# GpSimd's second residual add ahead of the power of the second layer norm, in an adaLN transformer block

## The edit

In each step GpSimd runs `x[s-2] += r2_row` (128 x 512) before `rstd2 = ve2 ** -0.5` of tile s - 1 (128 x 1), not after it. Both keep the semaphores that they wait for and set.

```diff
--- before.py
+++ after.py
@@ -1176,15 +1176,15 @@
                         pool.wait_ge(r1_step, R1_DONE)
                         xt = x_sb[:, t, :]
                         pool.tensor_tensor(xt, xt, r1_row[:], ALU.add).then_inc(r1_added, 1)
-                    t = s - 1
-                    if has(t):
-                        pool.wait_ge(ve2_made, t + 1)
-                        pool.tensor_tensor(rstd2[:], ve2[:], minus_half[:, 0:1], ALU.pow).then_inc(rstd2_made, 1)
                     t = s + R2
                     if has(t):
                         pool.wait_ge(n2_made, t + 1)
                         xt = x_sb[:, t, :]
                         pool.tensor_tensor(xt, xt, r2_row[:], ALU.add).then_inc(r2_added, 1)
+                    t = s - 1
+                    if has(t):
+                        pool.wait_ge(ve2_made, t + 1)
+                        pool.tensor_tensor(rstd2[:], ve2[:], minus_half[:, 0:1], ALU.pow).then_inc(rstd2_made, 1)
                     if s == 1:
                         split_ff(1)
 
```

## The program it belongs to

```python
mod = (_silu(L0_c) @ L0_wmod).reshape(L0_c.shape[0], 6, 1, -1)
sa, ca, ga, sb, cb, gb = (mod[:, 0], ..., mod[:, 5])
ga = (2 * (ga >= 0) - 1) * jnp.maximum(jnp.abs(ga), 0.25)
gb = (2 * (gb >= 0) - 1) * jnp.maximum(jnp.abs(gb), 0.25)
h = _layernorm(x, axis=-1) * (1 + ca) + sa
x = x + ga * attn(h)        # windows of 128 rows, 64 apart, scores over all 512 columns, then Wo and bo
h = _layernorm(x, axis=-1) * (1 + cb) + sb
x = x + gb * ffn(h)         # h @ (W + up_aux @ (lora_up @ (lora_down @ down_aux))).T + b
```

## Baseline

| | before |
|---|---|
| median of 3 runs | 274.36 us (272.69 to 295.73) |
| the profiled execution | 273.37 us, span 271.5 us on its slowest core |
| spans of the eight cores | 268.9 to 271.5 us |
| TensorE matmul busy | 246.2 us, 91% |
| VectorE busy | 217.6 us, 80% |
| ScalarE busy | 144.6 us, 53% |
| GpSimd busy | 126.2 us, 46% |
| chain that ended last | PE 63%, DVE 18%, DMA 11%, ACT 4% |

### Its profile

The page is one execution under the profiler, slowest core; times in us unless marked ns, Lnnn a source line. Parts: engine busy times, 40 slices in busy tenths (PEclk is TensorE's granted clock), DMA queues, the critical chain, the costliest instruction groups (busy, mean ns, idle before and its releaser), DMA issues.

```text
span 271.5 us, 3899 instructions; the slowest of 8 cores (268.9 to 271.5 us)
## 1 busy us (share of the span) xinstructions
PE 246.2 (91%) x1244; PEld 201.8 (74%) x1244; DVE 217.6 (80%) x528; ACT 144.6 (53%) x388; POOL 126.2 (46%) x126
## 2 busy tenths in 40 slices
PE   6993779898199979999999999999999999999984
PEld 6782557676187858888888888888888887887764
DVE  2586799989989988988887888888676867886764
ACT  4640785397053676557473837555373445445432
POOL 2031053299228688291735537283350615633560
PEclk9998699999669999999999999999999999999999
DMA  7999838570431010101010010101101010110012
GB/s 155 272 313 327 279 104 257 168 274 0 114 117 40 2 39 1 41 1 39 0 42 30 9 39 2 39 1 42 39 0 41 0 39 0 41 40 32 7 42 77
DMA packets 10680, 21.07 MB, mean 78 GB/s; under 512 B 1294, under 2 KB 1550, under 8 KB 10660
## 3 DMA queue, kind: packets, MB, share of 16 engines
q1 hardware_dynamic: 10372, 20.82, 24.1%
q10 hardware_dynamic: 288, 0.01, 0.1%
HBM read 16.63 MB, written 4.19 MB: 77 GB/s over the span
## 4 chain that ended last, share of the span: by engine, by line
PE 63%; DVE 18%; DMA 11%; ACT 4%; issue 3%; SPq 0%; POOL 0%; DVEq 0%; ACTq 0%
DVE stage L812 7%; DMA x_sb<-wv_wo 5%; PE bank_o L310 5%; PE bank_v L310 5%; PE bank_v L311 5%; PE bank_v L312 5%; PE bank_o L312 5%; PE bank_o L311 5%; PE bank_s L310 3%; PE bank_t L518 3%; DMA x_sb<-wq_wk 3%; PE bank_s L312 3%; PE bank_s L311 3%; DMA stage<-wmodT 3%; PE bank_y L312 2%
## 5 line engine op out<-in xcount | busy, mean ns | idle before, releaser
L577 ACT ACTIVATE h<-bank_t,modc 128x128 f32<-128x128 f32 x116 | 43.6, 458 | 13.4 <-PE bank_t L322 10.8
L1075 POOL TENSOR_TENSOR h2T<-h,h2T 128x512 fp32r<-128x512 f32 (+1 forms) x16 | 19.7, 1230 | 47.7 <-ACT h2T L569 47.7
L1075 POOL TENSOR_TENSOR hT<-h,hT 128x512 fp32r<-128x512 f32 (+1 forms) x20 | 24.1, 1214 | 25.6 <-ACT hT L569 25.6
L748 ACT ACTIVATE soft<-bank_s,neg_max 64x128 f32<-64x128 f32 x64 | 22.7, 356 | 20.8 <-DVE neg_max L1021 20.6
L569 ACT ACTIVATE pT<-bank_s 128x256 fp32r<-128x256 f32 x16 | 6.2, 385 | 41.6 <-PE bank_s L495 41.6
L812 DVE CUSTOM_DVE_ANT_0 stage<-stage,r_row 128x512 f32<-128x512 f32 x24 | 26.9, 1171 | 1.1 <-DMA stage<-wmodT 1.1
L310 PE MATMUL bank_v<-vo_w,hT 128*128 128x512 f32 x68 | 26.7, 392 | 0.0
L311 PE MATMUL bank_v<-vo_w,hT 128*128 128x512 f32 x68 | 26.6, 392 | 0.0
L312 PE MATMUL bank_v<-vo_w,hT 128*128 128x512 f32 x68 | 26.5, 389 | 0.0
L310 PE MATMUL bank_s<-hT,uT 128*128 128x256 f32 x64 | 19.4, 304 | 7.1 <-DVE uT L927 7.1
L1079 POOL TENSOR_TENSOR rstd<-ve,minus_half 128x1 f32<-128x1 f32 x12 | 7.7, 646 | 36.4 <-DVE ve L773 36.4
(11 more groups left out here) (261 smaller groups left out, 711.7 us busy)
## 6 DMA issues: line engine op xcount, KB each, us to landing
stage<-wmodT SPq DMA_DIRECT2D x6, 1024.0 KB, 9.8
x_sb<-x SPq DMA_DIRECT2D x16, 256.0 KB, 7.0
out<-x_sb SPq DMA_DIRECT2D x15, 256.0 KB, 2.1
x_sb<-wv_wo SPq DMA_DIRECT2D x4, 512.0 KB, 15.0
x_sb<-wq_wk SPq DMA_DIRECT2D x3, 512.0 KB, 8.1
stage<-wT SPq DMA_DIRECT2D x1, 1024.0 KB, 10.9
x_sb<-wq_wk SPq DMA_DIRECT2D x2, 256.0 KB, 3.2
r_row<-bo SPq DMA_DIRECT2D x1, 256.0 KB, 7.5
```

What stands on the lines that cost most here:

```text
L577: last = act.activation(dst[:, k, :], src[:, chunk(k)], ACT.Identity, bias=modc[:, bias, k:k + 1], scale=modc[:, scale, k:k + 1])
L748: last = act.activation(dst[rows, keys], scores[rows, keys], ACT.Exp, bias=neg_max[rows, half + w:half + w + 1], scale=SCALE, accum_out=su ...
L1075: return pool.tensor_tensor(dst, src, high.bitcast(F32), ALU.subtract)
```

## Expected

TensorE was taken to bound the kernel from the second tile on. Four late steps (2.6 us) and the end (0.2 us) gave 2.8 us of 274.4; with the page's execution at 273.4, the forecast was 271.3 us, range 269.4 to 273.8.

## Measured

Change in run time: -0.63%.

The changed kernel takes 271.37 us (median of 6 runs, 270.90 to 271.77), the kernel before 273.0 us beside it. The ratio is 0.9937, with a 95% interval of 0.9921 to 0.9952: a gain of 1.7 us (1.3 to 2.2), clear of the noise and far within 2%.

What follows compares the result with a forecast made beforehand.

Steps and rivals of the forecast that it cites:

- The place of the gain: Last four steps and the very end: products come sooner there, 2.6 and 0.2 us; TensorE loses nothing in the middle steps.
- 0.65 us for each of the four steps: Last four steps: both VectorE products about 0.6 us sooner, covering nearly all of 0.70 us of waits; 2.6 us in all.
- About 0.05 us given back to the low half of the probabilities: Last four steps: the low half of the probabilities becomes the next limit, at about 0.05 us.
- The tail, 0.2 us: Very end: the add delays the power by 0.8 us, normalisation falls from 1.50 to 0.54 us; 0.2 us gained.
- The middle steps, nothing lost: Middle steps: normalisation ends at 171.36, not 171.03; low half moves from 172.56 to about 172.9, wanted at 173.1, in time.
- The sum: Whole kernel: 2.8 us gained of 274.4; with the page's execution at 273.4, the time put at 271.3 us.
- The way to the other side: Nine middle steps: later power and longer scaling delay the low half 0.5 us each; 4.5 us against 2.8, ending at 276.

## Afterwards

### Why the prediction was right in its direction and its time, and too high in its sum

The main cause of the measured 1.7 us: in the last four steps GpSimd's add of 128x512 no longer runs under VectorE's scaling of the probabilities (line 1039). That instruction falls from 0.96 to 0.35 us, and TensorE, which waits there for what VectorE makes of it, gets it sooner: each of these steps is 0.40 us shorter. Two runs show that the overlap was the cost. With the order of before and the add held until after the normalisation, the kernel gained 1.6 us (ratio 0.9941) and the last steps shrank from 9.42 to 9.02 us; with the order of before and an add of one column in those steps (GpSimd 0.19 us), they shrank to the same 9.02 us.

Point by point:

- **The place of the gain: right.** The forecast was that only the last four steps and the tail pay, as TensorE waits for VectorE nowhere else. With the swap in the steps from 12 on alone, the stretches of the trace shrink by 1.93 us (ratio 0.9898); with the swap up to step 11 alone, the last steps stay at 9.43 us. The overlap alone does not cost time. In the three steps before the last four the scaling already took 0.96 us under the add, and the swap brought it to 0.35 us there too, yet these steps stay at 11.70 us, as TensorE's transposes came 1.92 us after their input was ready:

```profile
191.62 0.96 DVE L1039 TENSOR_SCALAR soft<-soft,weights 128x256 f32<-128x256 f32 x1
192.62 0.48 DVE L1041 SCALAR_TENSOR_TENSOR soft<-soft,weights 128x256 f32<-128x256 f32 x1
...
195.02 0.38 PE L495 MATMUL bank_s<-ident,soft 128*128 128x128 f32 x2
```

- **0.65 us for each of the four steps: too large.** The forecast took 0.44 + 0.26 = 0.70 us of idle time of the weight loads in each of them as time lost by TensorE, and that reading failed. Here are the matmul starts of a late step before the change, and then after it:

```profile
256.16 0.39 PE L312 MATMUL bank_o<-ff_w,h2T 128*128 128x512 f32 x1
...
256.57 0.44 PE L495 MATMUL bank_s<-ident,soft 128*128 128x128 f32 x2
...
257.03 0.66 PE L518 MATMUL bank_t<-ident,n 128*128 128x128 f32 x4
...
257.44 0.48 PE L310 MATMUL bank_o<-ff_w,h2T 128*128 128x512 f32 x1
```

```profile
254.94 0.39 PE L312 MATMUL bank_o<-ff_w,h2T 128*128 128x512 f32 x1
...
255.17 0.38 PE L495 MATMUL bank_s<-ident,soft 128*128 128x128 f32 x2
255.38 0.60 PE L518 MATMUL bank_t<-ident,n 128*128 128x128 f32 x4
...
255.74 0.47 PE L310 MATMUL bank_o<-ff_w,h2T 128*128 128x512 f32 x1
```

  The three gaps were 0.41, 0.46 and 0.41 us and are 0.23, 0.21 and 0.36 us: 0.18 + 0.25 + 0.05 = 0.48 us to be had. The weight load of line 495 sits idle 0.44 us, but its turn comes one matmul early (after the change it starts at 254.94 us, 0.23 us before its own matmul and beside the one ahead), so the first part of its wait is hidden behind the matmul still running. The Trainium skill has this in "TensorE: Matmul & The Clock Gate", in the table at its head, row on the queue depth: weight loads are pulled ahead of matmuls in flight. The trace agrees, by the 0.23 us of that start, and by 0.44 us of idle load against 0.18 us between matmuls.

- **About 0.05 us given back to the low half of the probabilities: too small.** VectorE makes this half after the transposes (line 765, fp32 products are taken in high and low halves), and TensorE loads it next. The wait for it became 0.23 to 0.24 us of idle load in each late step, and 0.07 to 0.10 us between matmuls. The net is 0.40 us a step. Over the four steps the trace has 0.18 + 3 x 0.40 + 0.24 = 1.62 us where the forecast had 2.6.

- **The tail, 0.2 us: right, a little small.** The forecast let the add delay the power of the last tile by 0.8 us and shorten its normalisation by 0.96. First before the change, then after it:

```profile
261.20 0.15 DVE L773 TENSOR_SCALAR ve<-mv 128x1 f32<-128x1 f32 x1
261.43 0.55 POOL L1182 TENSOR_TENSOR rstd<-ve,minus_half 128x1 f32<-128x1 f32 x1 [0.49 <-DVE ve L773]
261.95 1.29 POOL L1187 TENSOR_TENSOR x_sb<-x_sb,r_row 128x512 f32<-128x512 f32 x1
262.02 1.50 DVE L1048 TENSOR_SCALAR n<-x_sb,mv,rstd 128x512 f32<-128x512 f32 x1 [0.67 <-POOL rstd L1182]
```

```profile
259.20 1.29 POOL L1183 TENSOR_TENSOR x_sb<-x_sb,r_row 128x512 f32<-128x512 f32 x1
259.57 0.15 DVE L773 TENSOR_SCALAR ve<-mv 128x1 f32<-128x1 f32 x1
260.45 0.55 POOL L1187 TENSOR_TENSOR rstd<-ve,minus_half 128x1 f32<-128x1 f32 x1
261.03 0.55 DVE L1048 TENSOR_SCALAR n<-x_sb,mv,rstd 128x512 f32<-128x512 f32 x1 [1.31 <-POOL rstd L1187]
```

  From the start of line 773, the variance, to the end of the normalisation it took 2.32 us (261.20 to 263.52) and takes 2.01 us (259.57 to 261.58): 0.31 us gained. The power starts 0.88 us after line 773 in place of 0.23, so 0.65 us later and not 0.8, and the normalisation takes 0.55 us in place of 1.50.

- **The middle steps, nothing lost: right in all but the first.** The forecast had the later power end the normalisation 0.33 us later, and the low half of the probabilities still come in time. It overlooked that line 1041, behind the scaling, would then run under the add (1.40 us, not 0.48), and that the power, which starts before line 1041 ends, would take 0.73 us and not 0.60. The low half therefore comes 0.46 to 0.48 us later against the probability transposes, not 0.33. What that costs depends on how early it came before. These are the end of the low half (line 765, `pT`) and TensorE's load for it (line 310, `bank_y`), in TensorE's step 3 and in a later full step, before the change:

```profile
111.84 0.41 DVE L765 TENSOR_TENSOR pT<-bank_s,pT 128x256 fp32r<-128x256 f32 x1
112.41 0.19 PEld L310 LDWEIGHTS bank_y<-v_sb,pT 128*128 128x128 f32 x1
...
172.15 0.41 DVE L765 TENSOR_TENSOR pT<-bank_s,pT 128x256 fp32r<-128x256 f32 x1
173.10 0.19 PEld L310 LDWEIGHTS bank_y<-v_sb,pT 128*128 128x128 f32 x1
```

  and after it:

```profile
111.96 0.42 DVE L765 TENSOR_TENSOR pT<-bank_s,pT 128x256 fp32r<-128x256 f32 x1
112.44 0.19 PEld L310 LDWEIGHTS bank_y<-v_sb,pT 128*128 128x128 f32 x1 [0.33 <-DVE pT L765]
...
172.64 0.42 DVE L765 TENSOR_TENSOR pT<-bank_s,pT 128x256 fp32r<-128x256 f32 x1
173.12 0.19 PEld L310 LDWEIGHTS bank_y<-v_sb,pT 128*128 128x128 f32 x1
```

  In the later step the low half was ready 0.54 us before its load and is now ready 0.06 us before it: nothing is lost, but almost all the room is used. In step 3 it was ready only 0.16 us before, so the load now waits 0.33 us, and step 3 to 4 takes 12.50 in place of 12.14 us. With the swap only up to step 11 the loss is there; with the swap only from step 12 on it is not. In step 3 VectorE starts the scaling 2.49 us ahead of the transposes, in the next steps 2.86 us; why it is later there was not settled.

- **The sum.** 2.8 us were forecast; the terms as measured are 1.62 + 0.31 - 0.36 = 1.57 us, and the timed runs have 1.7. The time of 271.3 us came out at 271.37 all the same, and that was luck: 271.3 + 2.8 is 274.1, a start between the 274.4 and the 273.4 us that were known, while the kernel before took 273.0 in the runs beside the new one. An error in the start hid the one in the gain.

- **The way to the other side**, the low half held up by 0.5 us in each of nine middle steps, had the size of the delay right (0.46 to 0.48 us) and its cost wrong: the loss of 0.36 us came in the one step with 0.16 us of room, and the other full steps had 0.5 us or more.

### What to carry to other kernels

An instruction off the bottleneck engine can set its pace by running under one that the bottleneck waits for. Look for a VectorE instruction whose longest time is far above its shortest (0.35 to 1.22 us here), see which GpSimd instruction it overlaps, and move that one into idle time, not merely under the next VectorE instruction. First see how long before its use the product is ready: with 1.92 us of room the same overlap cost nothing, with none it cost 0.40 us a step. Move it only in the steps that pay: the swap from step 12 on gained 0.36 us more in the trace than the swap everywhere. And take what a wait on TensorE costs from the distance between matmul starts; the idle time of its weight loads was 0.70 us where 0.48 us could be had, and 0.40 us came out.

### What the runs showed of the hardware

The size of the stretching, and what it falls on, was more than expected. Under GpSimd's 128x512 add the `tensor_scalar` of 128x512 takes 1.51 us in place of 0.54, and the `scalar_tensor_tensor` of 128x256 with two SBUF inputs 1.40 in place of 0.48. In both cases VectorE's instruction ends 0.28 or 0.29 us after the add does (171.03 against 170.75 us before; 170.54 against 170.25 after), and the scaling of a late step, 0.96 us in place of 0.35, ends 0.15 us after it (255.99 against 255.84). So none of them ends before the add is done, and each then needs only about half of the time that it takes alone; what it does in the other half while the add runs is not shown. GpSimd's add hardly suffers (1.34 us in place of 1.29), its power somewhat more (0.73 in place of 0.55). Instructions that read PSUM beside one SBUF tensor (line 765, 0.69 us) and the batch-norm statistics (line 784, 0.68 us while GpSimd is busy with 128x512) do not change.

"SBUF — State Buffer" in the Trainium skill, section "Who interferes with whom", states this: a VectorE instruction with two SBUF inputs contends with a GpSimd instruction that reads SBUF, and one in a 2-port mode, which `tensor_scalar` can enter, contends with GpSimd for a shared pair of ports; whoever comes second waits for the whole of the other's instruction. The traces agree for VectorE behind GpSimd in that it ends only after the add, by the 0.15 to 0.29 us above. For GpSimd behind VectorE there is one row: a subtraction of 128x512 that starts 0.22 us after VectorE's line 987, which reads two SBUF tensors for 0.81 us, takes 1.75 us in place of 1.29 (at 102.05 us after the change).
